# Projections of six attention runs moved into the runs' own first steps, and the presets of the stacks into two other blocks

### Which function is being tuned?

```python
def attn(x, Wq, Wk, Wv):                       # 16 heads of 8 features
    q, k, v = heads(x @ Wq.T), heads(x @ Wk.T), heads(x @ Wv.T)
    p = softmax(q @ k^T * scale)               # causal in the cross-attention
    return merge(p @ v)
def xattn(x, ctx, ...):  q from layernorm(x); k, v from ctx
def expert_e(x):         q, k, v = x @ iw.T + ib; then attn, then an MLP
```

### What was edited?

The block `project` is gone. Its work is a class `Projection` whose nine turns each engine carries out inside the attention's own steps: turns 0 and 1 in step 0, then one each in steps 1, 2 and 3, and turns 5 to 8 all in step 4, always ahead of the step's own work. Turn k transposes group k and projects group k-1. It uses one bank each for transposes, q, k and v (before: two each), and the layer norm writes in place. The extra matmuls of the steps before step 5 are taken out. The gates of expert 0 are computed behind its attention. The first presets move into the loading block, the second ones into `project_linear`, on ACT after its last group.

```diff
--- before.py
+++ after.py
-def preset_stacks(nc, m, s):
...
+def minus_ones_loaded(sp, m, s, ones):
+    sp.wait_ge(*s.preset(1))
+    sp.dma_start(m.Kd[15:128:16].bitcast(F32), ones).then_inc(s.preset.sem, 16)
+    sp.wait_ge(*s.preset(17))
...
+class Projection:
+    TURNS = {0: (0, 1), 1: (2,), 2: (3,), 3: (4,), 4: (5, 6, 7, 8)}
...
+    def steps_of(self, step, i, q):
+        if isinstance(i, int) and i == 0:
+            for k in self.TURNS.get(q, ()):
+                step(k, k % 2, k < NG, k > 0)
+    def sync(self, sp, k, p, this, before):
+        m, s = self.m, self.s
+        if self.ctx is not None and this:
+            sp.wait_ge(*s.v_done(k - 1))
+            sp.dma_start(m.CT[:, p, :], self.ctx[:, self.cols(k)]).then_inc(s.ct_loaded[p].sem, 16)
+    def gpsimd(self, pool, k, p, this, before):
+        m, s = self.m, self.s
+        if self.ln:
+            if k == 0:
+                rstd_on(pool, m.front, s, 0, 0, G)
+            if k + 1 < NG:
+                rstd_on(pool, m.front, s, k + 1, 1 - p, G)
+    def tensor(self, pe, k, p, this, before):
+        m, s = self.m, self.s
+        if self.turn and this:
+            if self.ln:
+                pe.wait_ge(*s.xn_ready(k + 1))
+            pe.wait_ge(*s.xt_ready(k))
+            for j in range(G):
+                last = pe.transpose(m.ps[4][:, j * S:(j + 1) * S], m.X[:, k * G + j, :], m.c("ident"))
+            last.then_inc(s.x_turned.sem, 1)
+        if before:
+            g, q = k - 1, 1 - p
+            if self.turn:
+                pe.wait_ge(*s.xt_ready(g + 1))
+            x = m.XTA[:, self.cols(g)]
+            pe.wait_ge(*s.q_ready(g))
+            pe.matmul(m.ps[5][:, :], self.wq, x, start=True, stop=True).then_inc(s.q_done.sem, 1)
+            if self.ctx is not None:
+                pe.wait_ge(s.ct_loaded[q].sem, 16 * (g // 2 + 1) + s.ct_loaded[q].base)
+                x = m.CT[:, q, :]
+            pe.wait_ge(*s.k_ready(g))
+            pe.matmul(m.ps[6][:, :], self.wk, x, start=True, stop=True).then_inc(s.k_done.sem, 1)
+            pe.wait_ge(*s.v_ready(g))
+            for j in range(G):
+                last = pe.matmul(m.ps[7][:, j * D:(j + 1) * D], x[:, j * S:(j + 1) * S], self.wv, start=True, stop=True)
+            last.then_inc(s.v_done.sem, 1)
+        if k == NG:
+            pe.wait_ge(*s.q_ready(NG))
+            pe.wait_ge(*s.k_ready(NG))
+            pe.wait_ge(*s.v_ready(NG))
+    def scalar(self, act, k, p, this, before):
+        m, s = self.m, self.s
+        if self.turn and this:
+            act.wait_ge(*s.x_turned(k + 1))
+            act.activation(m.XTA[:, self.cols(k)], m.ps[4][:, :], ACT.Copy).then_inc(s.xt_ready.sem, 1)
+        if before:
+            g = k - 1
+            act.wait_ge(*s.q_done(g + 1))
+            if self.bq is None:
+                act.activation(m.QT[:, self.cols(g)], m.ps[5][:, :], ACT.Copy).then_inc(s.q_ready.sem, 1)
+            else:
+                act.activation(m.QT[:, self.cols(g)], m.ps[5][:, :], ACT.Identity, bias=self.bq).then_inc(s.q_ready.sem, 1)
+            act.wait_ge(*s.k_done(g + 1))
+            if self.bk is None:
+                act.activation(m.KT[:, self.cols(g)], m.ps[6][:, :], ACT.Copy).then_inc(s.k_ready.sem, 1)
+            else:
+                act.activation(m.KT[:, self.cols(g)], m.ps[6][:, :], ACT.Identity, bias=self.bk).then_inc(s.k_ready.sem, 1)
+            if self.bv is None:
+                act.wait_ge(*s.v_done(g + 1))
+                act.activation(m.V[:, g * G:(g + 1) * G, :, 0:HD],
+                               m.ps[7][:, :].rearrange("p (b h d) -> p b h d", b=G, h=H),
+                               ACT.Copy).then_inc(s.v_ready.sem, 1)
+    def vector(self, dve, k, p, this, before):
+        m, s = self.m, self.s
+        if self.ln:
+            x = lambda g: lambda j: m.X[:, g * G + j, :]
+            if k == 0:
+                ln_stats(dve, m.front, s, 0, 0, G, x(0), 1e-5)
+            if k + 1 < NG:
+                ln_stats(dve, m.front, s, k + 1, 1 - p, G, x(k + 1), 1e-5)
+            if this:
+                ln_apply(dve, m.front, s, k, p, G, x(k), x(k)).then_inc(s.xn_ready.sem, 1)
+        if before and self.bv is not None:
+            g = k - 1
+            dve.wait_ge(*s.v_done(g + 1))
+            for j in range(G):
+                last = dve.tensor_tensor(m.V[:, g * G + j, :, 0:HD],
+                                         m.ps[7][:, j * D:(j + 1) * D].rearrange("p (h d) -> p h d", h=H),
+                                         self.bv.rearrange("p (h d) -> p h d", h=H), ALU.add)
+            last.then_inc(s.v_ready.sem, 1)
...
-def attention(nc, m, s, *, causal, scale, w_out, target):
+def attention(nc, m, s, front, *, causal, scale, w_out, target):
...
         @block.sync
             def step(i, q, on):
+                front.steps_of(lambda *at: front.sync(sp, *at), i, q)
...
         @block.tensor
             def step(i, q, on):
-                if on[0] and not on[LAG_T]:
-                    keep_up(FIRST if not on[1] else FILLING)
+                front.steps_of(lambda *at: front.tensor(pe, *at), i, q)
                 if on[LAG_S]:
...
         @block.scalar
                     act.wait_ge(*s.mixed(t.b))
+                    act.wait_ge(s.v_ready.sem, s.v_ready.base + NG)
...
         @block.vector
                     dve.wait_ge(s.stacked[t.slot].sem, t.round * CHUNK + s.stacked[t.slot].base)
+                    made = min(t.chunk // 2 + 1, NG) if isinstance(t.chunk, int) else NG
+                    dve.wait_ge(*s.q_ready(made))
+                    dve.wait_ge(*s.k_ready(made))
...
-def project(nc, m, s, *, ln, source, ctx, wq, wk, wv, bq=None, bk=None, bv=None, keep=False):
...
 def project_linear(nc, m, s, ctx_t):
             pipeline(sp, NG, 1, step)
+            minus_ones_loaded(sp, m, s, ones)
...
             pipeline(act, NG, 1, step)
+            zero = m.c("lower")[:, 0]
+            act.activation(ones, bcast(m.c("ones")[0:96, 0], 1, PAIR), ACT.Copy, scale=-1.0)
+            act.activation(m.Kd.rearrange("p c r s -> p (c r s)"), bcast(zero, 1, 3072), ACT.Copy).then_inc(s.preset.sem, 1)
+            act.activation(m.Qd.rearrange("p c r s -> p (c r s)"), bcast(zero, 1, 3072), ACT.Copy)
+            act.activation(m.QB.rearrange("p a r j s -> p (a r j s)"), bcast(zero, 1, 4096), ACT.Copy)
...
 def program(nc, x, ctx_t, weights, experts, consts, out):
             sp.dma_start(m.W[:, :], weights[:, WEARLY:WCOLS]).then_inc(rest_loaded, 16)
+            minus_ones_loaded(sp, m, s, ones)
             sp.wait_ge(x_loaded, 32)
...
+            pool.memset(m.Qd.bitcast(F32), 0.0)
+            pool.memset(m.QB[:, 1].bitcast(F32), 0.0)
...
+            dve.memset(ones, -1.0)
+            dve.memset(m.Kd.bitcast(F32), 0.0).then_inc(s.preset.sem, 1)
+            dve.memset(m.QB[:, 0].bitcast(F32), 0.0)
...
-    preset_stacks(nc, m, s)
-    project(nc, m, s, ln=False, source="x", ctx=None, wq=w("a_wq"), wk=w("a_wk"), wv=w("a_wv"))
-    attention(nc, m, s, causal=False, scale=r8, w_out=None, target="x")
+    front = Projection(m, s, ln=False, turn=True, ctx=None, wq=w("a_wq"), wk=w("a_wk"), wv=w("a_wv"))
+    attention(nc, m, s, front, causal=False, scale=r8, w_out=None, target="x")
...
-    preset_stacks(nc, m, s)
     project_linear(nc, m, s, ctx_t)
...
+        front = Projection(m, s, ln=e == 0, turn=e == 0, ctx=None, wq=we("wq"), wk=we("wk"), wv=we("wv"),
+                           bq=we("bq"), bk=we("bk"), bv=we("bv"))
+        attention(nc, m, s, front, causal=False, scale=r8, w_out=we("ow"), target="y")
         if e == 0:
             gates(nc, m, s)
-        attention(nc, m, s, causal=False, scale=r8, w_out=we("ow"), target="y")
```

More of the change, by code:

```diff
@@ L298, in upto, with __init__, cols, close @@
 def upto(n):
     return min(n, B) if isinstance(n, int) else n
-def attention(nc, m, s, *, causal, scale, w_out, target):
+class Projection:
+    LAST = 4
+    TURNS = {0: (0, 1), 1: (2,), 2: (3,), 3: (4,), 4: (5, 6, 7, 8)}
+    def __init__(self, m, s, *, ln, turn, ctx, wq, wk, wv, bq=None, bk=None, bv=None):
+        self.m, self.s = m, s
+        self.ln, self.turn, self.ctx, self.wq, self.wk, self.wv = ln, turn, ctx, wq, wk, wv
+        self.bq, self.bk, self.bv = bq, bk, bv
+    def cols(self, g):
+        return slice(g * G * S, (g + 1) * G * S)
+    def steps_of(self, step, i, q):
[83 more added lines that the diff above has]
+            last.then_inc(s.v_ready.sem, 1)
+    def close(self):
+        s = self.s
+        s.close(q_done=NG, k_done=NG, v_done=NG, q_ready=NG, k_ready=NG, v_ready=NG)
+        if self.turn:
+            s.close(x_turned=NG, xt_ready=NG)
+        if self.ln:
+            s.close(stats=NG, means=NG, spread=NG, vars=NG, rstd=NG, nmean=NG, xn_ready=NG)
+        if self.ctx is not None:
+            for q in range(2):
+                s.ct_loaded[q].base += 16 * (NG // 2)
@@ L349, in step @@
             def step(i, q, on):
```

(69 more changed lines are left out.)

### What does the profiler show before the change?

The page is one execution under the profiler, slowest core; times in us unless marked ns, Lnnn a source line. Parts: engine busy times, 40 slices in busy tenths (PEclk is TensorE's granted clock), DMA queues, the critical chain, the costliest instruction groups (busy, mean ns, idle before and its releaser), DMA issues. The chain is left out here.

```text
span 3288.8 us, 72407 instructions
## 1 busy us (share of the span) xinstructions
PE 2606.6 (79%) x22340; PEld 1788.8 (54%) x22340; DVE 2206.9 (67%) x5592; ACT 1560.7 (47%) x3062; POOL 1827.6 (56%) x2159
## 2 busy tenths in 40 slices
PE   5889968988778988877997443798789779878973
PEld 3555635666546666434775332465556546555652
DVE  2774656767557666556776977586757757684877
ACT  2664546676336676214664000375247327624741
POOL 2764636666236664148885532475457537654754
PEclk9999989999989999989999667899899889989986
DMA  3222200000000000000000000120022012101200
GB/s 127 88 67 67 77 22 0 0 0 0 1 1 0 0 0 0 0 15 1 0 0 14 13 0 15 40 91 31 15 79 83 1 35 95 48 0 61 97 6 26
DMA packets 98573, 100.21 MB, mean 30 GB/s; under 512 B 10144, under 2 KB 94432, under 8 KB 97760
## 3 DMA queue, kind: packets, MB, share of 16 engines
q1 hardware_dynamic: 98400, 98.04, 9.1%
HBM read 17.06 MB, written 2.10 MB: 6 GB/s over the span
## 5 line engine op out<-in xcount | busy, mean ns | idle before, releaser
L515 DVE TENSOR_REDUCE small<-banks 128x8 f32<-128x1024 f32 x384 | 465.9, 1219 | 193.3 <-PE banks L395 190.4
L366 POOL CAST blocks<-stack 32x512 fp32r<-32x512 f32 x768 | 474.0, 617 | 90.0 <-PE banks L411 33.9
L474 ACT ACTIVATE ring<-banks 128x1024 f32<-128x1024 f32 x384 | 393.4, 1024 | 183.0 <-PE banks L411 175.6
L827 POOL TENSOR_TENSOR small<-small,C 128x4 f32<-128x4 f32 (+1 forms) x144 | 175.2, 1219 | 397.3 <-DVE small L809 397.3
L411 PE MATMUL banks<-blocks,stack 128*128 128x512 f32 x768 | 307.5, 478 | 22.5 <-ACT ring L474 11.3
L1140 ACT ACTIVATE arena<-banks,arena 128x128 f32<-128x128 f32 x512 | 191.9, 456 | 148.6 <-DVE arena L1216 147.1
L454 PE MATMUL banks<-ring 128*32 128x128 f32 x6144 | 210.6, 278 | 3.1 <-ACT ring L488 1.2
L1031 PE MATMUL banks<-W,arena 128*128 128x512 f32 x384 | 209.0, 628 | 2.6 <-ACT arena L1183 2.6
L1195 DVE TENSOR_TENSOR arena<-banks,arena 128x512 f32<-128x512 f32 x128 | 87.9, 687 | 182.2 <-ACT arena L1133 182.2
L347 POOL TENSOR_TENSOR arena<-arena,ring 128x256 f32<-128x256 f32 x192 | 140.3, 738 | 115.8 <-PE banks L411 58.8
L454 PEld LDWEIGHTS banks<-ring 128*32 128x32 f32 x6144 | 158.9, 111 | 74.0 <-issue 42.6
(11 more groups left out here) (263 smaller groups left out, 6808.1 us busy)
## 6 DMA issues: line engine op xcount, KB each, us to landing
stack<-ring SPq DMA_DIRECT2D x384, 128.0 KB, 2.1
stack<-arena SPq DMA_DIRECT2D x192, 128.0 KB, 2.1
W<-experts SPq DMA_DIRECT2D x4, 1220.0 KB, 5.4
W<-weights SPq DMA_DIRECT2D x1, 4422.0 KB, 15.7
ring<-ctx_t SPq DMA_DIRECT2D x16, 256.0 KB, 2.8
blocks<-small SPq DMA_DIRECT2D x192, 16.0 KB
out<-X SPq DMA_DIRECT2D x8, 256.0 KB, 2.3
C<-consts SPq DMA_DIRECT2D x1, 643.0 KB, 4.5
```

The lines of the kernel that those rows point to most:

```text
L366: pool.tensor_copy(m.QB[rows, t.par, :, j, :], m.Qd[rows, t.slot, :, t.half].bitcast(F32)).then_inc(s.blocked.sem, 1)
L474: act.activation(m.PTS[:, (2 * t.at + u) % 3], m.banks[:, 4:6, :], ACT.Exp, scale=scale).then_inc(s.exped.sem, 1)
L515: dve.tensor_reduce(m.mxs[:, t.par, 2 * u:2 * u + 2, :], m.banks[:, 2 * u:2 * u + 2, :].rearrange("p j (r s) -> p j r s", r=NU), AXX, ALU. ...
L827: pool.tensor_tensor(m.rv[:, p, 0:n], m.ve[:, p, 0:n], m.c("minus_half")[:, 0:n], ALU.pow).then_inc(s.rstd.sem, 1)
```

### What were the times without the change?

| what | us |
| --- | --- |
| median of the runs | 3287.7 |
| the profiled execution, and its span | 3290.89, 3288.8 |
| busy PE / DVE / POOL / ACT | 2606.6 / 2206.9 / 1827.6 / 1560.7 |
| first presets: POOL starts; their DMA is issued (L293) | 16.44; 20.07 |
| large load of W (L2131): issued; median from issue to landing | 11.11; 15.7 |
| cross-attention: last PE work of the run before starts; second scores of this run start | 217.43; 268.62 |
| second presets: POOL starts; DVE starts on the linear projection | 1786.93; 1793.66 |
| expert 0: last adding of v's bias starts; first split of the attention starts, after the gates | 2087.59; 2097.41 |
| expert 1: DVE ends the stage before; second group's q starts | 2367.13; 2373.93 |

### Did it help?

The kernel now needs 1.0% less time.

The changed kernel takes 3253.77 us (median of four runs, 3246.06 to 3257.95) against 3287.01 us of the kernel before in the same comparison: a ratio of 0.9896, with a 95% interval of 0.9874 to 0.9919. It is about 33 us faster; 56 us had been forecast. The profiled execution took 3255.13 us, its span is 3253.3 us.

The account below looks back on a forecast made before the run. No engine was held full where the change acts; the path to the second scores, behind turns 5 to 8 on PE, sets the end. Savings 41 + 13 + 6 + 6.7 - 11 = 55.7 us gave 3232 us, range 3210 to 3260.

Parts of the forecast that it names:

- The gain is overlap with the stack of the first pair: In the attention fills: projection turns overlap splits and DMA stacks; the path setting the end runs to the second scores.
- Experts 1 to 3, forecast 41 us: Fills of experts 1 to 3: second scores at +25 us instead of 38.9, saving 13.6 us each, 41 in all.
- First attention, forecast 13: First self-attention's fill: nine turns of 3.05 us bring second scores at about +27.7 instead of 40.5 us, 13 saved.
- its presets save nothing: First attention's presets: no gain, as their DMA still lies behind the load of W, landing at about 27 us.
- Cross-attention, forecast 6: Cross-attention's fill: DVE's layer norm paces turns at 3.3 us; second scores at +44 instead of +50, 6 us saved.
- Expert 0, forecast 11 us slower: Expert 0's fill: v's bias waits for the same turn's PE work (about 3.5 us); nearly 8 us a turn, 11 more.
- The way to slower: Six fills: without extra matmuls PE stays at half clock, turns about 5.1 us, kernel about 3335 us; chance of slower 0.03.
- Second presets, forecast 6.7: End of the linear projection: ACT has time there for the second presets, giving back 6.7 us.

### Why was the prediction right in direction and range, and where it failed?

The change moves the projections of six attentions into the first steps of the attentions themselves, and two presets into other blocks. A projection is nine turns, each of which transposes one group of four sequences and projects the group before; turns 0 to 4 stand ahead of the first scores on PE and turns 5 to 8 ahead of the second. The forecast was 3232 us, in a range of 3210 to 3260; the kernel takes 3253.8, about 33 us less than the kernel before. The main cause is the forecast one: the first pair of sequences is now split and stacked beside the turns. The experts 1 to 3 are 35.8 us shorter with it, of which 28.7 depend on the place of the turns, and the first attention is 11.9 us shorter, while a serial chain between DVE and PE adds 21.7 us to expert 0. Of the forecast sum the loss in expert 0 was put at half its size and the gain in the cross-attention at over twice its size; the other terms came out 0.5 to 5.2 us short. All the misses point the same way, and the result lies within the range because that reached 28 us above the forecast.

**The gain is overlap with the stack of the first pair: right.** The forecast said that splits and DMA stacks would run beside the turns, and that the second scores, which stand behind turns 5 to 8 on PE, would set the end. In expert 1 PE is done with turn 4 at 2379.2 and waits only 1.48 us for the stack, where before the change 10.4 us lay between the last projection and the first scores, 9.1 of them extra matmuls. With all nine turns put into step 0, and no block, copy or extra matmul brought back, DVE splits the first pair only behind the last adding of v's bias, PE waits 8.42 us for the stack, and 28.7 of the 35.8 us that the experts 1 to 3 had won are lost (the kernel: 3286.2 us). So the place of the turns carries about four fifths of their gain; the missing blocks, copies and extra matmuls are left with the other 7.1 us, which no run divides between them.

**Experts 1 to 3, forecast 41 us: 35.8.** The second scores were put at 25 us after the stage before and come at 26.8 to 27.4. (From its own figures, 38.9 us less 25, the forecast should have had 13.9 us an expert instead of 13.6.) The turns at full clock are the forecast 2.6 us each; the first products run at the lower clock (2.04 us for a pair instead of 1.02), and in expert 1 the stack is 1.5 us later than turn 4.

**First attention, forecast 13: 12.** That its presets save nothing also held: the DMA that writes the -1 rows of the stacks is issued at 11.05, right behind the load of W at 10.57, which takes 15.6 us from issue to landing, and PE starts at 27.12 where the attention's first work before the change was at 27.70. With an issue some 9 us earlier than before, the block still ends with the landing of W. The Trainium skill says of a queue, in "DMA: Bandwidth & Descriptors", section "Queues, rings and completion order", that on each DMA engine descriptors are consumed in ring order. The trace agrees: SyncE waits 11.4 us for this small transfer at the end of the loading block.

```profile
SPq L2108 <- DMA stack<-ring: 11.4, 1, 11.4
```

The weights of the first attention land about 15.3 (issued at 2.80, 12.5 us to landing), before that wait, and the block does not wait for W itself. Whether an issue ahead of the load of W would save these 11 us no run shows.

**Cross-attention, forecast 6: 2.3.** The forecast let DVE's layer norm pace the turns at 3.3 us and put the second scores at 44 us; they come at 48.2. Turns 2 to 4 follow at 3.05 to 3.1 us, the pace of PE. DVE stops for the first maxima, as forecast, and PE stands idle for 5.2 us; but behind that DVE runs ahead (its last layer norm of the run ends at 244.7), and PE, which begins turn 5 at the lower clock (1.91 us for a pair), works on turns 5 to 8 from 240.8 to 254.1, 13.4 us. The end was set by PE after its wait, not by the pace of DVE. The forecast also left out a stop: the split of the first pair stands ahead of turn 2's layer norm on DVE and waits 4.72 us for k, and PE is idle for 3.1 us behind it. With all nine turns in step 0, where neither stop falls among the turns, this attention reaches its second maxima 5.5 us sooner.

**Expert 0, forecast 11 us slower: 21.7 slower. This is the step that failed, by its size.** The forecast saw the cause: v's bias is added in the same turn as the layer norm on which the matrix work ahead of it waits, so the engines work one after the other. It priced PE's part of the turn at about 3.5 us, at the full clock, and the turn at nearly 8. In the trace PE's part takes 6 us and most turns 9.6 to 10.3, with a mean granted clock of 0.67: in the serial turns PE mostly stands idle for 3.7 to 5.4 us at a time, and most of its work then runs at the lower level (1.2 GHz; 1.91 us against 1.02 us for the same pair of products). With twelve matmuls that nobody reads put into PE's idle time of each turn, and the order left serial, the granted clock is 1.00, most turns take 7.0 to 7.3 us, the stage is 16 us shorter and the kernel takes 3238.0 us. With the bias added one turn later instead, and no extra matmul, the stage is 25 us shorter and the kernel takes 3229.5 us. So the serial order is the cause, and the lower clock raised its price: at full clock the order alone costs 5.6 us against the kernel before, less than the forecast 11, in turns of 7.0 to 7.3 us and not nearly 8; the lower clock adds 16. The step that failed is PE's part of the turn, put at its price at the full clock (3.5 us forecast, 3.3 measured there) where it ran at the lower one (6 us): the forecast priced the order at about twice what it costs and the clock at nothing.

**The way to slower.** The forecast named it as PE at half its clock through all the turns, without the extra matmuls, at 3335 us. It came true for the most part in one fill of six, the one with the serial order. In the first attention the pair of products takes 1.92 us in the first projecting turn and 1.02 in all the others; in the experts 1 to 3 the granted clock from the first product to the second scores is 0.94, 0.89 and 0.89, with PE at work for 23.6 to 24.8 of some 26 us. On the two levels the Trainium skill says, in "TensorE: Matmul & The Clock Gate", section "Part 1: The HAM clock gate (the "warmup" mystery)", that the throttled level is the default and that activity releases it. The trace agrees: the twelve extra matmuls of the kernel that runs them took 4.64 us at the start of expert 0, and 2.75 us in the turns after it.

**Second presets, forecast 6.7: 6.2.** ACT filled the stacks for 9.2 us at the end of the linear projection (1874.2 to 1883.4), while DVE worked there until 1892.7, so they cost nothing; the stage begins without the block that stood ahead of it.

### What carries over to other kernels?

When a stage is folded into the fill of the next one, write down for each engine the order of its work within one turn and look for a chain that goes from an engine to another and back inside it: here such a chain on DVE and PE made one fill 21.7 us longer, and taking the returning work one turn later gave back 25. Price such a chain at the lower clock of PE, from rows that show it: here its waits went with a granted clock of 0.67, and matmuls put into them brought 1.00. And what makes a fill short is the early start of its longest latency (here the split and the stack of the first pair), not the blocks saved: put ahead of it only the work it needs.

### What did the runs show of the hardware?

Filling PE's waiting time with unread matmuls gave 16 us in one stage, the fill of expert 0, at little cost: in five of its seven later turns with a layer norm they ended before the data came (PE still waited 1.1 to 2.7 us for DVE), in the other two they held PE up by 1.2 and 0.3 us, and the granted clock of the turns rose from 0.67 to 1.00. The better order, with a granted clock of only 0.80, still beat it by 8.5 us. Waits alone do not fix the clock: with the same serial order, but all nine turns in the attention's first step, PE also waited 3.7 us before most turns, and the granted clock was 0.83. The cause of this difference stays open.
